# First attention: the causal mask moved from TensorE matmuls into VectorE's row-maximum pass

### Which function is being tuned?

```python
# x: 4 x 512 x 256; two pre-LayerNorm layers
x = x + attn0(layernorm(x)); x = x + moe0(layernorm(x))
x = x + attn1(layernorm(x)); x = x + moe1(layernorm(x))

def attn0(x):                      # 16 heads of 128, causal
    q = (x @ Wq + bq).reshape(b, h, t, dh)
    k = (x @ Wk + bk).reshape(b, t, h, dh).transpose(0, 2, 3, 1)
    v = (x @ Wv + bv).reshape(b, t, h, dh).transpose(0, 2, 1, 3)
    logits = einsum('bhtd,bhds->bhts', q, k) / sqrt(dh)
    weights = softmax(logits + triu(-inf, k=1))
    out = einsum('bhts,bhsd->bhtd', weights, v)
    return out.transpose(0, 2, 1, 3).reshape(b, t, h * dh) @ Wo + bo
```

### What was edited?

A row of 512 float32 columns, `causal_row`, is made once: zeros, and in its last 128 columns the triangle, brought into the order of the queries by one matmul. The mask matmuls in `scores` go. In `peak_of`, `reduce_max` becomes `tensor_tensor_reduce`: it adds the last columns of `causal_row` to the scores, writes the sums back to the same PSUM bank, and gives the row maximum through the accumulator. A no-op stands ahead of each bank's group. `to_order` and `causal_row` are allocated for the first layer only, and the permutation matrix for the constants phase only.

```diff
+LOWEST = -3.0e38
 def constants_phase(...):
+        from_order_bf = m.sb("from_order_bf", [P, P], BF16)
+        ordered_bank = m.ps("ordered")
...
+            pool.memset(causal_row[:, :], 0.0).then_inc(zeroed, 1)
+            pool.wait_ge(zeroed, 6)
...
+        @block.tensor
+        def _(pe):
+            pe.wait_ge(shaped, 5)
+            pe.matmul(ordered_bank[:, 0:P], from_order_bf[:, :], causal_bf[:, :], start=True, stop=True).then_inc(ordered, 1)
+
+        @block.scalar
+        def _(act):
+            act.wait_ge(ordered, 1)
+            act.wait_ge(zeroed, 6)
+            act.copy(causal_row[:, SEQ - P:], ordered_bank[:, 0:P]).then_inc(copied, 1)
+            act.wait_ge(copied, 1)
...
             def scores(u, bank):
...
-                    split_matmul(pe, out, queries, both(kT[b % 2], slice(None), slice(j * SEQ, j * SEQ + (i + 1) * P)), True, False)
-                    last = pe.matmul(out[:, i * P:], from_order_bf[:, :], causal_bf[:, :], start=False, stop=True)
+                    last = split_matmul(pe, out, queries, both(kT[b % 2], slice(None), slice(j * SEQ, j * SEQ + (i + 1) * P)), True, True)
...
             def peak_of(p, u, bank):
                 dve.wait_ge(scores_ready, 3 * g + bank + 1)
+                dve.nop(nofuse=True)
                 for i, col in SCORE_TILES[bank]:
                     c = STAT[i]
-                    last = dve.reduce_max(peak[:, u % 2, c:c + 1], score_bank[bank][:, col:col + (i + 1) * P], AX.X)
+                    rows = score_bank[bank][:, col:col + (i + 1) * P]
+                    last = dve.tensor_tensor_reduce(out=rows, in0=rows, in1=causal_row[:, SEQ - (i + 1) * P:], scale=1.0, scalar=LOWEST,
+                                                    op0=ALU.add, op1=ALU.max, accum_out=peak[:, u % 2, c:c + 1])
```

More of the change, by code:

```diff
@@ L74, in both, with constants_phase @@
     return tuple(t[index] for t in pair)
-def constants_phase(nc, x_dram, x_loaded, x_sb, ident, ident_bf, causal_bf, to_order, from_order_bf):
+def constants_phase(nc, x_dram, x_loaded, x_sb, ident, ident_bf, causal_bf, to_order, causal_row):
     with ExitStack() as ctx:
         m = Memory(nc, ctx, "cst")
-        zeroed, shaped = m.sem("zeroed"), m.sem("shaped")
+        from_order_bf = m.sb("from_order_bf", [P, P], BF16)
+        ordered_bank = m.ps("ordered")
+        zeroed, shaped, ordered, copied = m.sem("zeroed"), m.sem("shaped"), m.sem("ordered"), m.sem("copied")
         block = ctx.enter_context(nc.Block())
@@ L98, in _ @@
             pool.memset(from_order_bf[:, :], 0.0).then_inc(zeroed, 1)
-            pool.wait_ge(zeroed, 5)
+            pool.memset(causal_row[:, :], 0.0).then_inc(zeroed, 1)
+            pool.wait_ge(zeroed, 6)
             for t in (ident, ident_bf):
@@ L341, in start, with attention0_phase @@
             sp.dma_start(self.wq_raw[c], Wq.rearrange("(k p) n -> p k n", p=P)[:, :, cols]).then_inc(loaded, 16)
-def attention0_phase(nc, loads, x_sb, xnT, ident, to_order, from_order_bf, causal_bf, Wk, Wv, Wo):
+def attention0_phase(nc, loads, x_sb, xnT, ident, to_order, causal_row, Wk, Wv, Wo):
     with ExitStack() as ctx:
@@ L1969, in two_layers @@
         causal_bf = m.sb("causal_bf", [P, P], BF16)
-        to_order = m.sb("to_order", [P, P])
-        from_order_bf = m.sb("from_order_bf", [P, P], BF16)
         zero_row = m.sb("zero_row", [P, 1, DM])
@@ L1981, in two_layers @@
         ln_signals = [m.sem("ln_" + name) for name in LN_SIGNALS]
-        constants_phase(nc, x, x_loaded, x_sb, ident, ident_bf, causal_bf, to_order, from_order_bf)
         with ExitStack() as layer:
+            l0 = Memory(nc, layer, "l0c")
+            to_order, causal_row = l0.sb("to_order", [P, P]), l0.sb("causal_row", [P, SEQ])
+            constants_phase(nc, x, x_loaded, x_sb, ident, ident_bf, causal_bf, to_order, causal_row)
             xnT = Memory(nc, layer, "l0").pair("xnT", [P, DK, TOKENS])
@@ L1989, in two_layers @@
                                 loads=lambda sp: loads.start(sp, Wq, bq, Wk, bk, Wv, bv, Wo, bo))
-                attention0_phase(nc, loads, x_sb, xnT, ident, to_order, from_order_bf, causal_bf, Wk, Wv, Wo)
+                attention0_phase(nc, loads, x_sb, xnT, ident, to_order, causal_row, Wk, Wv, Wo)
             begin_zero_rows(nc, zero_row, rows_dram, rows_zeroed)
```

### What did one profiled run look like?

How to read it: one execution, slowest core, us unless ns; L and a number is a source line. 1 busy time by engine, 2 the same in 40 slices (tenths; PEclk the granted TensorE clock), 3 DMA queues, 4 the chain that set the end, 5 groups by cost and what they waited for, 6 DMA issues and landing times. The chain is left out here.

```text
span 1661.9 us, 29904 instructions
## 1 busy us (share of the span) xinstructions
PE 1390.2 (84%) x9458; PEld 1216.2 (73%) x9490; DVE 1060.8 (64%) x2636; ACT 884.9 (53%) x2255; POOL 546.8 (33%) x765
## 2 busy tenths in 40 slices
PE   3899999999999999995899987589999995029970
PEld 3788889888888888885699876377777773018860
DVE  6576767666767667675455564598999984804433
ACT  4555555555555555555343435487777774415530
POOL 4232223122232323220466641344444440550016
PEclk9999999999999999997899997799999997559985
DMA  3000000000000000004100002843444307023324
GB/s 124 20 2 1 20 1 19 0 19 0 19 0 19 0 19 0 1 1 151 52 26 14 12 25 64 188 54 52 50 50 57 44 1 209 26 98 108 105 86 136
DMA packets 75037, 77.77 MB, mean 47 GB/s; under 512 B 6449, under 2 KB 71137, under 8 KB 74977
## 3 DMA queue, kind: packets, MB, share of 16 engines
q1 hardware_dynamic: 71136, 66.52, 17.3%
q0 software_dynamic: 3840, 10.49, 2.2%
HBM read 51.82 MB, written 25.17 MB: 46 GB/s over the span
## 5 line engine op out<-in xcount | busy, mean ns | idle before, releaser
L432 POOL TENSOR_TENSOR l0a_probs<-l0a_probs,a_inverse 128x128 f32<-128x128 f32 x64 | 25.7, 402 | 520.2 <-DVE a_inverse L737 520.2
L1379 ACT ACTIVATE a_probs<-a_score,a_shift 128x128 f32<-128x128 f32 (+3 forms) x256 | 134.4, 528 | 53.6 <-DVE a_shift L1448 53.6
L642 ACT ACTIVATE l0a_probs<-a_score,a_shift 128x128 f32<-128x128 f32 (+3 forms) x256 | 134.9, 530 | 48.7 <-DVE a_shift L732 48.7
L745 DVE TENSOR_TENSOR a_pT_lo<-a_turn,a_pT_hi 128x384 fp32r<-128x384 f32 (+1 forms) x192 | 114.9, 599 | 21.9 <-ACT a_pT_hi L652 21.9
L1459 DVE TENSOR_TENSOR a_pT_lo<-a_turn,a_pT_hi 128x384 fp32r<-128x384 f32 (+1 forms) x192 | 111.9, 594 | 18.7 <-ACT a_pT_hi L1390 17.8
L652 ACT CAST a_pT_hi<-a_turn 128x384 fp32r<-128x384 f32 (+1 forms) x192 | 97.4, 512 | 47.7 <-PE a_turn L523 40.9
L1444 DVE TENSOR_REDUCE a_peak<-a_score 128x1 f32<-128x128 f32 (+3 forms) x256 | 118.7, 484 | 4.3 <-PE a_score L1293 4.3
L728 DVE TENSOR_REDUCE a_peak<-a_score 128x1 f32<-128x128 f32 (+3 forms) x256 | 118.4, 483 | 1.4 <-PE a_score L516 1.4
L1278 POOL TENSOR_SCALAR a_probs<-a_probs,a_inverse 128x256 f32<-128x256 f32 (+2 forms) x192 | 110.3, 592 | 0.0
L434 POOL TENSOR_SCALAR l0a_probs<-l0a_probs,a_inverse 128x256 f32<-128x256 f32 (+2 forms) x192 | 110.0, 591 | 0.0
L1301 PE MATMUL a_turn<-all_ident,a_probs 128*128 128x128 f32 x640 | 105.5, 281 | 3.4 <-DVE a_pT_lo L1459 2.1
(11 more groups left out here) (281 smaller groups left out, 5094.0 us busy)
## 6 DMA issues: line engine op xcount, KB each, us to landing
l_qs<-qk_parts SPq DMA_DIRECT2D x56, 128.0 KB, 4.6
l_ks<-qk_parts SPq DMA_DIRECT2D x56, 128.0 KB, 8.5
slot_rows<-all_zero_row SPq DMA_DIRECT2D x1, 6144.0 KB, 19.6
qk_parts<-p_parts SPq DMA_DIRECT2D x16, 384.0 KB, 2.9
e_rows<-slot_rows SPq DMA_DIRECT2D x48, 128.0 KB, 2.0
slot_outs<-e_outs SPq DMA_DIRECT2D x48, 128.0 KB, 1.7
l1f_w_lo<-in_L_ffn_w_dram SPq DMA_DIRECT2D x4, 1408.0 KB, 11.9
all_x<-in_L_attn_x_dram SPq DMA_DIRECT2D x4, 512.0 KB, 5.5
```

The source lines that it names most:

```text
L642: last = act.activation(probs[u % 2][:, TRI[i]:TRI[i] + (i + 1) * P], score_bank[bank][:, col:col + (i + 1) * P], ACT.Exp, bias=shift[:, u ...
L745: dve.tensor_tensor(pT[1][:, at:at + width], turn_bank[group % 2][:, 0:width], f32(pT[0][:, at:at + width]), ALU.subtract).then_inc(turn_r ...
L1379: last = act.activation(probs[u % 4][:, TRI[i]:TRI[i] + (i + 1) * P], score_bank[bank][:, col:col + (i + 1) * P], ACT.Exp, bias=shift[:, u ...
```

### How fast was the old version?

| what | value |
|---|---|
| median of 3 runs | 1661.89 us (1660.38 to 1665.87) |
| the profiled execution: its own time, its span | 1663.67 us, 1661.9 us |
| span's TensorE, VectorE, ScalarE, GpSimd busy | 84%, 64%, 53%, 33% |
| 300 to 600 us (inside the first attention): TensorE busy | 297.42 of 300 us, granted clock 1.00 |
| same stretch: VectorE, ScalarE, GpSimd busy | 202.38, 169.12, 76.72 us |
| row-maximum reduces of 128, 256, 384 columns, 50 to 690 us | 281, 415, 548 ns each |
| ScalarE's accumulator read after an exponential | 198 ns each |

### Did it help?

New time over old: 0.9906, so faster.

The changed kernel takes 1645.81 us (1644.5 to 1649.04, five runs) against 1660.38 us of the kernel before on the same chip. The ratio is 0.9906, 95% interval 0.9884 to 0.9927: 15.6 us faster by the ratio, 14.6 us between the two medians. The forecast was 1671 us, range 1648 to 1692, and slower the likeliest side. Two executions, one of the kernel before (2793 us) and one of the kernel with the plain maximum put back (5494 us), stood far above all others and are left out of the ratios.

A forecast was written before the change was run, and what follows sets the result against it. TensorE was taken to bound the first attention, with VectorE's chain using up the slack: 4 x 0.3 + 3 x 0.05 + about 0.3 gives 1.6 us per head pair, 13 over eight, less a few, constants about 1: 1671 us, range 1648 to 1692.

The forecast's parts named there:

- What TensorE gains: First attention on TensorE: removing four mask matmuls saves some 0.12 us per mask, 0.4 us per unit, 25 us in all.
- What VectorE pays: VectorE's row-maximum part: slower passes, accumulator reads showing 0.1 us per tile and three no-ops add about 0.75 us per unit.
- The slack: Between value evacuation and the key projection into its bank: 0.43 us; less in the query-projection slot, about 0.7 in other odd slots.
- Its rule: Even slots of the first attention: VectorE's growth less the slack, 0.75 - 0.43 = +0.3 us each, not -0.4.
- The way to the other side: Accumulator read hidden, VectorE grows only 0.3 us per unit, within slack: about 1645 us; faster by over 0.3% had 0.29.

### Why was the prediction wrong?

A unit is one head of one batch; a slot is the stretch of TensorE's program that serves one unit, and eight slots make a step, of which there are eight. Slot 7 of a step also projects the queries.

**The main cause.** TensorE sets the pace of the first attention, and four mask matmuls, 0.4 us, went from each unit. With the masks gone and the plain row maximum kept, the kernel took 1640.5 us, 1.4% below the kernel before, and a step 2.8 us less. With the mask matmuls kept beside the new VectorE pass it took 1663.2 us, 0.2% above, so neither the pass nor the new places of the constants bring the gain. The new pass makes VectorE's part of a unit 0.37 us longer. Slots 2, 4, 6 and 8 hide that, slot 7 pays 0.36 us for it and slots 1, 3 and 5 pay 0.1 to 0.2 us, 0.8 us per step. What is left, 2.0 us per step, is the measured gain of about 15 us.

**What TensorE gains: right.** The forecast read 0.12 us per mask behind a long matmul and took 0.4 us per unit. With the plain maximum kept, six of the eight slots became shorter by 0.38 to 0.42 us.

**What VectorE pays: the step that failed.** The forecast took 0.75 us per unit: 0.06 per tile for a two-operation form, 0.1 per tile for the accumulator read, and the rest for the no-ops. Measured from the first pass to the last shift it is 0.37. The pass over 512 columns takes 700 ns, 10 more than the plain reduce, not 61; only that of 384 columns grew by 50. The four accumulator reads are recorded with 142 ns each, but one starts together with the next pass, and the other three start before the recorded end of their own pass: in the two banks with one pass, the operation that needs the maximum comes only 0.06 to 0.07 us later behind the start of the pass than with a reduce. About 0.12 us appeared in the place of the third no-op and nothing in the places of the first two; no run left the no-ops out, so that this is their price is not shown. With three more small additions, which brought VectorE's part to 0.73 us over the old one (and somewhat more in two of the eight slots), the kernel took 1664.8 us, 19 us more than the changed kernel and 0.2% more than the one before. So most of the 25 us between the forecast of 1671 us and the measured 1645.8 us is this term; with it right as forecast, the gain would have been lost, but 1671 us would not have been reached.

**The slack: one slot taken for all.** The forecast read 0.43 us between the value evacuation and the next key projection, and used it for all four even slots. It was slot 6, the tightest one, where ScalarE stands behind the staging of a bias; slots 2, 4 and 8 had 1.02 to 1.03 us. Its rule, that a slot changes by what VectorE's part grows less the slack, held where the slack was the slot's own. With 0.73 us more on VectorE, slot 6 should change by 0.73 - 0.43 = +0.30 us and measured +0.35, slot 2 by 0.73 - 1.03 = -0.30 and measured -0.25. Slots 1 and 3 came out 0.14 us longer than the rule gives, slot 8 0.1 us shorter. Slots 2, 4 and 8 were 0.2 to 0.4 us shorter than before, where the forecast had each 0.3 us longer; this is the main part of what parts that kernel's 1665 us from 1671.

**Where the expected gain stopped.** In slots 6 and 7 TensorE gained nothing: both stayed as long as before, where the forecast had each some 0.3 us longer. In slot 7 the second output job finds its bank unread for 0.34 us, since VectorE adds the output rows behind its score work; with the plain maximum this wait went and the slot was 0.36 us shorter. In slot 6 TensorE waits 0.36 us for the split probabilities, and with the plain maximum it did so too, at 9.80 us. ScalarE makes the high part of these probabilities and stood behind the copy of the key bias; with that wait moved behind its exponentials the slot fell to 9.21 us and the kernel to 1641.8 us. Part of this was there before the change: the value product of slot 6 already came 0.2 us later than in other slots.

**The way to the other side: nearly the number, and part of the mechanism.** The forecast named the hidden accumulator read and a growth of 0.3 us per unit within the slack, with 1645 us, and gave it 0.29. Measured were 0.37 us and 1645.8 us. But the growth was not within the slack everywhere, which cost 0.8 us per step, and slot 6 gave no mask time back, which cost 0.4; the forecast did not say where in its 25 us the missing part would stay, so the close number is in part luck.

### What carries over to other kernels?

When work moves from the bounding engine to another, the price is what that engine's part adds between the starts of its first and last instruction, and it is paid only beyond the slack. What the bounding engine gains uses up the same slack: a gap of 1.03 us before the change had shrunk to 0.29 us, by 0.34 of price and 0.40 of gain. So the same pass cost 0.1 us per step beside the TensorE work with the masks and 0.8 us beside that without them. Read the slack in every kind of slot before using it in a sum: here one of four even slots had 0.43 us and the three others 1.02 to 1.03.

### What did the runs show of the hardware?

- VectorE's add-and-maximum over PSUM and SBUF with the sums written back to PSUM takes 700 ns for 512 columns, 423 for 256 and 289 for 128, within 10 ns of a plain reduce of the same scores; 384 columns take 598 against 548. Why that one size grew by more was not tried.
- The accumulator read is recorded with 142 ns, yet from the start of the pass to the start of the operation that needs its result it is only 0.06 to 0.07 us more than with a reduce, for a bank with one pass and one read.
- A bfloat16 mask matmul of 128 columns is recorded with 229 ns, and removing four of them saves TensorE 0.38 to 0.42 us, about 0.10 us each: neither the recorded duration nor the 0.04 us from its own start to the next matmul's start is its price. A part falls on the matmul behind it (0.31 us to the next start instead of 0.23).
- A VectorE addition of 64 columns with both operands in SBUF is recorded with 0.21 to 0.23 us in slot 2 and with 0.56 us in slot 5, where GpSimd splits weights from SBUF to SBUF at the same time. That the one causes the other was not tried.
